# First layer norms on rows instead of columns, and most text turned inside the first attention's start

### What does this kernel compute?

```python
# x: 16 images 3x96x96, txt: 16 x 128 x 256;  36 patches + 128 text tokens = 164 tokens per batch
def _L0_tok_ref(x, g1, b1, W_mlp, b_mlp, g2, b2):
    x = patches(x)                                  # 16 x 36 x 768
    x = layer_norm(x, g1, b1)                       # eps -1e-05
    x = jnp.einsum('bnp,pd->bnd', x, W_mlp) + b_mlp # 768 -> 256
    return layer_norm(x, g2, b2)
h = _L0_tok_ref(x, ...)
h = jnp.concatenate([h, txt], axis=1)
h = h + _L0_attn_ref(_layernorm(h), ...)   # 16 heads of 16, q and k normalised per head, softmax
h = h + _L0_ffn_ref(_layernorm(h), ...)    # silu(gate) * up, hidden 768
h = h + _L1_attn_ref(_layernorm(h), ...)   # own layer norm, scores clipped to +-10
h = h + _L1_ffn_ref(_layernorm(h), ...)    # gelu, hidden 1024, binarised weights
```

### What does the change do?

The second and the first attention's layer norm of image tokens are made on rows of 96 (patch rows on partitions), with row statistics, and the results are turned into columns. Text rows get statistics on rows too; batches 0 to 3 are done in the first stage, and batches 4 to 15 are normalised and turned inside the first attention's start, where also the plain text is turned (it is needed later, at the residual). Fills of the stacked buffers move from GpSimd to VectorE, or ahead. A third of the patch normalisation and half of the scaling after the turn move to ScalarE. The second tile's root goes to GpSimd, and its rescaling stands behind the sixth group of maxima. The load of the first feed-forward's weights moves behind tile 0 of the attention, and their turning by one tile.

```diff
+            def dve_stats(self, v):
+                for b in range(self.b0, self.b9):
+                    v.bn_stats(row_stats[:, b, 0, :], tx[:, b, :]).then_inc(self.s["stats"], 1)
+                for b in range(self.b0, self.b9):
+                    v.wait_ge(self.s["stats"], b - self.b0 + 1)
+                    v.bn_aggr(row_mv[:, b, :], row_stats[:, b, :, :]).then_inc(self.s["mv"], 1)
+
+            def dve_root(self, v):
+                s, w = self.s, slice(self.b0, self.b9)
+                v.wait_ge(s["mv"], self.b9 - self.b0)
+                v.tensor_scalar(row_ve[:, w], row_mv[:, w, 1], -0.5, -0.5 * EPS, ALU.mult, ALU.add).then_inc(s["ve"], 1)
+                v.wait_ge(s["ve"], 1)
+                root_guess(v, row_ve[:, w], row_rs[:, w], s["root"])
+                root_steps(v, True, row_ve[:, w], row_rs[:, w], row_t[:, w], s["root"], 0)
+                v.wait_ge(s["root"], ROOT_DVE - 1)
+                v.scalar_tensor_tensor(out=row_nb[:, w], in0=row_mv[:, w, 0], scalar=-1.0, in1=row_rs[:, w],
+                                       op0=ALU.mult, op1=ALU.mult).then_inc(s["nb"], 1)
+
+            def act_normal(self, act, b):
+                act.wait_ge(self.s["nb"], 1)
+                act.activation(self.normal[:, b - self.b0, :], tx[:, b, :], ACT.Identity, scale=row_rs[:, b:b + 1],
+                               bias=row_nb[:, b:b + 1]).then_inc(self.s["normal"], 1)
+
+            def turn(self, pe, b, rows_of, u):
+                for x in range(2):
+                    for c in range(KD):
+                        m = pe.transpose(bank[b][:, (x * KD + c) * P:(x * KD + c + 1) * P], rows_of(2 * u + x)[:, c * P:(c + 1) * P], ident[:, :])
+                return m
+
+            def pe_turn(self, pe, u):
+                n = u - self.b0 // 2
+                pe.wait_ge(self.s["normal"], 2 * n + 2)
+                b = self.banks[n % len(self.banks)]
+                claim(pe, b, self.s["low"], n + 1)
+                self.turn(pe, b, lambda b: self.normal[:, b - self.b0, :], u).then_inc(self.s["turn"], 1)
+
+            def act_high(self, act, u):
+                n = u - self.b0 // 2
+                act.wait_ge(self.s["turn"], n + 1)
+                src = bank[self.banks[n % len(self.banks)]][:, :].rearrange("p (b c t) -> p b c t", b=2, c=KD)
+                act.activation(text_of(xh, u), src, ACT.Copy).then_inc(self.s["high"], 1)
+
+            def dve_low(self, v, u):
+                n = u - self.b0 // 2
+                v.wait_ge(self.s["high"], n + 1)
+                src = bank[self.banks[n % len(self.banks)]][:, :].rearrange("p (b c t) -> p b c t", b=2, c=KD)
+                v.tensor_tensor(text_of(xl, u), src, text_of(xh, u), ALU.subtract).then_inc(self.s["low"], 1)
+
+            def pe_plain(self, pe, u):
+                claim(pe, u % 2, self.s["plain"], u + 1)
+                self.turn(pe, u % 2, lambda b: tx[:, b, :], u).then_inc(self.s["pturn"], 1)
+
+            def act_plain(self, act, u):
+                act.wait_ge(self.s["pturn"], u + 1)
+                act.activation(text_of(hT, u), bank[u % 2][:, :].rearrange("p (b c t) -> p b c t", b=2, c=KD), ACT.Copy).then_inc(self.s["plain"], 1)
...
-                for par in range(2):
-                    for buf, r0, r9 in ((qs[par][0], 32, 64), (qs[par][0], 64, P), (qs[par][1], 0, 64), (qs[par][1], 96, P),
-                                        (ks[par], 32, 64)):
...
-                        p.memset(buf[r0:r9, :, :].bitcast(I32), 0).then_inc(s["zero_q"], 1)
...
-                    p.memset(ks[par][96:P, :, :], 1.0).then_inc(s["zero_q"], 1)
...
-                p.memset(vp[1][:, :, :, :, :, :], 1.0).then_inc(s["zero_q"], 1)
...
-                for q in range(NT):
-                    lns[q].pool_lo(p, q)
+                for par in range(2):
+                    p.memset(ks[par][:, :, :].bitcast(I32), 0).then_inc(s["zero_q"], 1)
...
+                    p.memset(ks[par][96:P, :, :], 1.0).then_inc(s["zero_q"], 1)
...
+                p.wait_ge(s["xnv"], GW)
+                p.memset(vp[1][:, :, :, :, :, :], 1.0).then_inc(s["zero_q"], 1)
...
+                for par in range(2):
+                    for hh in range(2):
+                        v.memset(qs[par][hh][:, :, :].bitcast(I32), 0).then_inc(s["zero_v"], 1)
+                v.memset(vp[0][:, :, :, :, :, :], 1.0).then_inc(s["zero_v"], 1)
...
+                    for c in range(2):
                         m = v.tensor_scalar(xn0[:, w, c, :, :], xs[:, c, :, w, :], mv[:, w, 0:1], rs0[:, w:w + 1],
                                             ALU.subtract, ALU.mult)
-                    m.then_inc(s["xn"], 1)
+                    m.then_inc(s["xnv"], 1)
...
+                v.wait_ge(s["txt_in"], 16)
+                first_rows.dve_stats(v)
+                first_rows.dve_root(v)
...
+                    three, ws = slice(3 * g, 3 * g + 3), range(3 * g, 3 * g + 3)
+                    for w in ws:
+                        v.wait_ge(s["mlp"], w + 1)
+                        v.tensor_tensor(hrow[:, w, :], bank[4 + w % 3][0:BH, 0:D], row_vec[:, 0, :], ALU.add).then_inc(s["hb"], 1)
+                    for w in ws:
+                        v.wait_ge(s["hb"], w + 1)
+                        v.bn_stats(stats2[:, w, 0, :], hrow[:, w, :]).then_inc(s["st2"], 1)
+                    for w in ws:
+                        v.wait_ge(s["st2"], w + 1)
+                        v.bn_aggr(mv2[:, w, :], stats2[:, w, :, :]).then_inc(s["mv2"], 1)
+                    for w in ws:
+                        v.wait_ge(s["mv2"], w + 1)
+                        v.scalar_tensor_tensor(out=trow[:, w, :], in0=hrow[:, w, :], scalar=mv2[:, w, 0:1], in1=row_vec[:, 1, :],
+                                               op0=ALU.subtract, op1=ALU.mult).then_inc(s["ta"], 1)
+                    v.wait_ge(s["sd2"], g + 1)
+                    v.reciprocal(rs2[:, three], sd2[:, three]).then_inc(s["rs2"], 1)
+                    v.wait_ge(s["rs2"], g + 1)
+                    for w in ws:
+                        v.wait_ge(s["ta"], w + 1)
+                        v.scalar_tensor_tensor(out=hrow[:, w, :], in0=trow[:, w, :], scalar=rs2[:, w:w + 1], in1=row_vec[:, 2, :],
+                                               op0=ALU.mult, op1=ALU.add).then_inc(s["hr"], 1)
+                    for w in ws:
+                        v.wait_ge(s["hr"], w + 1)
+                        v.bn_stats(stats3[:, w, 0, :], hrow[:, w, :]).then_inc(s["st3"], 1)
+                    for w in ws:
+                        v.wait_ge(s["st3"], w + 1)
+                        v.bn_aggr(mv3[:, w, :], stats3[:, w, :, :]).then_inc(s["mv3"], 1)
+                    v.wait_ge(s["mv3"], 3 * g + 3)
+                    v.tensor_scalar(ve3[:, three], mv3[:, three, 1], -0.5, -0.5 * EPS, ALU.mult, ALU.add).then_inc(s["ve3"], 1)
+                    v.wait_ge(s["ve3"], g + 1)
+                    root_guess(v, ve3[:, three], rs3[:, three], s[f"root{g}"])
+                    root_steps(v, True, ve3[:, three], rs3[:, three], t3[:, three], s[f"root{g}"], 0)
+                    v.wait_ge(s[f"root{g}"], ROOT_DVE - 1)
+                    v.scalar_tensor_tensor(out=nb3[:, three], in0=mv3[:, three, 0], scalar=-1.0, in1=rs3[:, three],
+                                           op0=ALU.mult, op1=ALU.mult).then_inc(s["nb3"], 1)
+                    if g == 0:
+                        first_rows.dve_low(v, 0)
+                first_rows.dve_low(v, 1)
...
-                for q in range(NT):
-                    lns[q].dve_center(v, q)
-                for q in range(NT):
-                    lns[q].dve_ve(v, q)
-                v.wait_ge(lns[0].s["ln_ve"], NT)
-
-                ve, rstd = (x[:, :, :].rearrange("p q j -> p (q j)") for x in spread)
-                root_guess(v, ve, rstd, lns[0].s["ln_root"])
-                root_steps(v, True, ve, rstd, places[NT + 3].rearrange("p c t -> p (c t)"), lns[0].s["ln_root"], 0)
-                v.wait_ge(lns[0].s["ln_root"], ROOT_DVE - 1)
-                for q in range(NT + 1):
-                    if q < NT:
-                        widen(v, lns[q].w["wide"][:, 0, :, :], lns[q].w["rstd"]).then_inc(lns[0].s["ln_root"], 1)
-                    if q:
-                        lns[q - 1].dve_scale(v, q - 1)
+                for g in range(2):
+                    for c in range(KD):
+                        v.wait_ge(s["ih"], 2 * g + c + 1)
+                        v.tensor_tensor(image_of(xl, c, g), by_patch(image_bank(g, c)), image_of(xh, c, g), ALU.subtract).then_inc(s["il"], 1)
...
+                for w in range(GW):
+                    a.activation(xn0[:, w, 2, :, :], xs[:, 2, :, w, :], ACT.Identity, scale=rs0[:, w:w + 1], bias=nb0[:, w:w + 1]).then_inc(s["xna"], 1)
...
+                def root(g):
+                    a.wait_ge(s["mv2"], 3 * g + 3)
+                    a.activation(sd2[:, 3 * g:3 * g + 3], mv2[:, 3 * g:3 * g + 3, 1], ACT.Sqrt, bias=eps_tok[0:BH, 0:1]).then_inc(s["sd2"], 1)
+
```

(233 more changed lines are left out.)

160 lines of the change are left out of this document (48 added, 112 removed).

### What does the profiler show before the change?

How to read it: one execution, slowest core, us unless ns; L and a number is a source line. 1 busy time by engine, 2 the same in 40 slices (tenths; PEclk the granted TensorE clock), 3 DMA queues, 4 the chain that set the end, 5 groups by cost and what they waited for, 6 DMA issues and landing times.

```text
span 993.6 us, 19173 instructions
## 1 busy us (share of the span) xinstructions
PE 789.4 (79%) x6984; PEld 480.2 (48%) x6984; DVE 674.7 (68%) x1536; ACT 504.4 (51%) x1066; POOL 396.3 (40%) x625
## 2 busy tenths in 40 slices
PE   0665668898788888887799897687799888979896
PEld 0443234554454545543465575353455455435564
DVE  7856555766768667574367667868877888886443
ACT  1212343556466465545444465365676675555554
POOL 9400531345355543321435456222342333235653
PEclk9987587799999999767799899696977997589998
DMA  8000243034041340400000016251453134000111
GB/s 231 1 0 1 96 75 63 15 57 104 9 70 29 42 70 2 69 2 1 1 1 2 1 45 114 92 84 41 69 82 56 46 65 55 2 1 15 28 29 42
DMA packets 65342, 44.91 MB, mean 45 GB/s; under 512 B 10368, under 2 KB 63936, under 8 KB 65248
## 3 DMA queue, kind: packets, MB, share of 16 engines
q1 hardware_dynamic: 65248, 43.68, 21.9%
HBM read 30.05 MB, written 13.43 MB: 44 GB/s over the span
## 4 chain that ended last, share of the span: by engine, by line
PE 39%; DVE 24%; issue 10%; ACT 7%; POOL 5%; SPq 1%; DMA 1%; POOLq 0%; DVEq 0%; ACTq 0%
PE bank L815 6%; DVE rden L1006 6%; PE bank L799 5%; PE bank L724 5%; DVE pr L995 4%; POOL r L1584 4%; PE bank L1282 4%; PE bank L758 3%; PE bank L778 3%; PE bank L836 3%; DVE nd L1003 3%; PE bank L246 2%; DVE rown L1008 2%; PE bank L743 2%; PE bank L1297 2%
## 5 line engine op out<-in xcount | busy, mean ns | idle before, releaser
L799 PE MATMUL bank<-qs,ks 114*128 114x164 f16 (+1 forms) x1024 | 160.8, 262 | 29.5 <-ACT pr L891 17.8
L815 PE MATMUL bank<-pr,vp 82*32 82x164 f32 x2048 | 143.5, 358 | 12.7 <-ACT pr L894 12.4
L969 DVE TENSOR_REDUCE mx<-bank 82x3 f32<-82x492 f32 (+1 forms) x192 | 113.3, 605 | 52.9 <-PE bank L758 51.7
L891 ACT ACTIVATE pr<-bank 82x328 f32<-82x328 f32 x256 | 106.1, 437 | 63.2 <-PE bank L799 61.1
L799 PEld LDWEIGHTS bank<-qs,ks 114*128 114x128 f16 (+1 forms) x1024 | 85.8, 106 | 104.5 <-ACT pr L891 32.4
L995 DVE TENSOR_SCALAR pr<-bank 82x328 f32<-82x328 f32 x256 | 112.7, 487 | 34.1 <-PE bank L799 33.9
L1045 POOL TENSOR_TENSOR ol<-on,oh 128x164 f16<-128x164 f32 x64 | 31.8, 497 | 210.5 <-ACT oh L928 210.5
L894 ACT ACTIVATE pr<-pr 82x1312 f32<-82x1312 f32 x64 | 83.0, 1297 | 40.2 <-DVE pr L995 39.7
L758 PE MATMUL bank<-ks,qs 112*128 112x164 f16 x512 | 74.5, 254 | 17.4 <-DVE mx L969 15.9
L1006 DVE RECIPROCAL rden<-nd 128x164 f32<-128x164 f32 x64 | 75.4, 1178 | 2.2
L1039 POOL TENSOR_TENSOR qkl<-qc,qkh 128x328 f16<-128x328 f32 x64 | 51.7, 808 | 61.9 <-ACT qkh L882 60.9
(11 more groups left out here) (242 smaller groups left out, 1678.3 us busy)
## 6 DMA issues: line engine op xcount, KB each, us to landing
qs<-bounce SPq DMA_DIRECT2D x112, 82.0 KB, 3.3
ks<-bounce SPq DMA_DIRECT2D x112, 82.0 KB, 4.0
bounce<-qkh SPq DMA_DIRECT2D x32, 164.0 KB, 2.2
bounce<-qkl SPq DMA_DIRECT2D x32, 164.0 KB, 2.8
out<-r SPq DMA_DIRECT2D x8, 320.0 KB
tx<-in_txt SPq DMA_DIRECT2D x4, 512.0 KB, 5.8
r<-in_L_ffn_w SPq DMA_DIRECT2D x2, 1024.0 KB, 6.8
xs<-in_x SPq DMA_DIRECT2D x3, 576.0 KB, 7.6
```

Of the source, the lines that this page charges most:

```text
L799: m = pe.matmul(self.expb[g % self.ER][:, kt * S:(kt + 1) * S], ks_flat[par][0:self.KX, k0:k0 + P], qs[par][hh][0:self.KX, c * JJ + jj, bb ...
L815: m = pe.matmul(self.avb[c][32 * jj:32 * jj + 32, hh * S:(hh + 1) * S], vp[par][:, bb, kt, c * JJ + jj, hh, :], pr[:, t % PR, jj, kt * S:( ...
L891: act.activation(pr[:, t % PR, jj, :], self.expb[g % self.ER][0:SH, 0:T], ACT.Exp, scale=DH ** -0.5).then_inc(s["ex"], 1)
L969: v.tensor_reduce(mx[:, bb, qt, 8 * hh + p0:8 * hh + p0 + n], self.maxb[u % 2][0:SH, 0:n * S].rearrange("p (h k) -> p h k", h=n), AX.X, AL ...
```

### How long did it take before?

| what | before |
|---|---|
| median of 3 runs | 994.47 us |
| the profiled execution | 995.42 us |
| its span on the core | 993.6 us |
| busy PE / PEld / DVE / ACT / POOL | 789.4 / 480.2 / 674.7 / 504.4 / 396.3 us |
| mean granted TensorE clock | 0.875 of full speed |

### What happened to the run time?

The kernel now needs 4.1% less time.

The changed kernel takes 953.0 us (median of 4 runs, 951.05 to 954.32) against 994.49 us (now four runs of the kernel before): a ratio of 0.9592 over all runs, 95% interval 0.9566 to 0.9618. The profiled execution took 953.06 us.

The account below looks back on a forecast made before the run. The prediction took the first stage to be a serial chain led by VectorE, not limited by TensorE throughput. 994.5 - 53 (stage) + 8 (attention's start) gave about 950 us, range 936 to 966.

Parts of the forecast that it names:

- The stage's end: First stage, up to the attention's first matmul: ends near 63 us instead of 115.99, 53 us less.
- The patch normalisation: First stage, VectorE: 20.6 us falls to about 7, with a third on ScalarE and GpSimd's fills moved earlier.
- The projection: First stage: 36 products of 256 columns instead of 24 of 288, about 16 us, ending near 44 us.
- The row chain: Second strip group: some 25 vector steps take about 10 us; scaling, turning and splitting behind it 5 more.
- The rival: Every row step costs 1.217 us and text falls wholly on the path: near 1000 us; no separate chance given.
- The attention's start: First matmul to first scores: 8 us charged, as first maxima's rows queue behind the second tile's queries.
- mostly wait: Between 115.99 and 159.93 us engines mostly wait for a root chain and transfers, hiding much added text work.
- The added work: Twelve text batches behind the stage: some 12 us each of VectorE and ScalarE, 10 us of TensorE.
- The steady attention: The attention's steady part: should not change.

### Why was the prediction right, and where its steps were not?

The main cause: the norms on rows replace the column norms. With the row form of the norms and all else of the change taken back in the first stage but small parts, the stage ended at 86.3 us and not 116.0: 29.7 of the 56.0 us that it lost, and 0.9707 of the whole time. The small parts (fills of the query buffers in half as many steps, ScalarE's function table loaded ahead) are what differs ahead of the norms; the patch normalisation ended at 32.3 us instead of 36.6, and they were not tried one by one. The 25.4 us behind that are the row form's. ScalarE's shares made 3.0 us more, the fills out of the way 8.3, the moved text 15.0; with the 29.7 they add up to the 56.0. The whole got 42.6 us of span, as the attention's start (from its first matmul to its first scores) took 8.5 us back and its first tile (from there to the first residual update) 4.7.

- **The time.** Forecast 950 us, range 936 to 966; measured 953.0.
- **The stage's end.** Forecast near 63 us; the first matmul behind it came at 60.0. The forecast's own steps end at 59 us (the projection at 44, 10 for the row chain, 5 behind it), so 4 us of the 63 belong to no step. The work was done at 58.9 us, and the attention began 1.1 us later. The column norms, 45.8 us from 70.18 to 115.99 us, go altogether, as said: no kernel with rows has them.
- **The patch normalisation.** It was to fall from 20.6 to about 7 us, because each step ran beside GpSimd's fills. It took 3.96 us. With the fills put back beside it, its steps took 1.351 us in the median, not 0.403, and the stage ended 8.4 us later. The reason was right, the size too cautious. The Trainium skill (SBUF — State Buffer, Terms) says that VectorE and GpSimd share a port pair, held for a whole instruction while the other blocks. The trace agrees: with the fills put back, the longest step, 3.478 us, spans three fills that follow one another from 14.16 to 17.62 us and ends 0.14 us behind them, and the next one, 2.45 us, ends 0.14 us behind the fill of 2.31 us that starts with it.
- **The projection.** Forecast about 16 us, from 28 to near 44; it took 8.49 and 7.98 us and ended at 44.3. Scaling 11.8 us by products and columns was enough for the work. The end is luck in part: the projection began at 25.6 us and paused for 2.2 us between its halves.
- **The row chain.** Forecast about 10 us and 5 behind it; from 44.6 to 53.0 us, 8.4, and then to 58.9, 5.9. The rival, row steps at the contended 1.217 us that give the whole gain back, did not come: they took 0.36 to 0.42 us. (The forecast put this rival near 1000 us; its 60 steps alone come to that, and its 35 us of text would stand on top.)
- **The attention's start.** Forecast 8 us more, measured 8.5, but the step that was to cause it failed: the rows of the first maxima were to "stand in the queue behind the second tile's queries". They were issued at 108.46 us, right after the copy that makes them (108.20 us, 0.24 us long), and the queries' last piece had been issued at 106.55 us. What ends last there is work of TensorE, VectorE and ScalarE: the first maxima start 34.8 us into the attention instead of 31.1, behind the turning of text, and the second tile's rescaling, 3.9 us of matmuls, now stands among the maxima. With all text back in the stage the start took 46.0 us and not 52.5, so 6.5 us are the text's. The other 2.1 us are there without the text too: in that kernel the first maxima start 28.8 us into the attention, sooner than before, but the rescaling among them holds the chain for 4.5 us. That the engines "mostly wait" here was misread as well: before the change TensorE was busy for 29.3 of the 43.9 us and VectorE for 22.4, and only ScalarE, with 14.0, mostly waited. The added work was near its forecast (12 us each of VectorE and ScalarE, 10 of TensorE): 10.8 (with the second tile's root gone from VectorE), 13.5 and 7.2 us. So the size was right, in part by luck.
- **The steady attention.** That it "should not change" failed in the first tile: 61.6 us for 56.9. The change moves the load of the feed-forward weights behind this tile, and the prediction gave that no price. The 2.3 MB are issued at 149.17 us, ahead of the next tile's stacked rows, whose last piece needs 7.68 us to land, and TensorE waits 5.2 us. With the load issued behind tile 1's rows, at 117.72 us, the tile took 56.9 us again, and the whole 944.55 us. Of the 8.1 us of span that this gained, 4.7 are this tile's, and 3.7 lie in the later tiles (0.3 went to the start). Two kernels with the load left late gained as much there, 3.3 and 3.9 us, so only the 4.7 are the load's. In other pairs the tile's price differs: it took 61.1 to 64.1 us in the three kernels with the load there, 54.5 to 57.7 in the four without.

The misses nearly cancelled, which is luck: 3 us more from the stage, 0.5 more in the start, 4.7 lost in the tile.

### What carries over to other kernels?

When a norm has to be followed by a turn, make its statistics on the side where a row is one instruction and the root works on a few numbers, and turn the result; here that was worth 25.4 us of a stage of 116.0. Read what a kernel's engines do beside each other before moving work to another engine: the fills beside VectorE cost 8.4 us of the stage, nearly three times the 3.0 us that the share given to ScalarE was worth. When a bulk load is moved, price it at its new place in the queue: ask which small transfer is issued right behind it, and who waits for that.

### What did the runs show of the hardware?

A vector step of 96x256 float32 from SBUF to SBUF took 0.403 us alone and 1.351 us in the median, 3.478 us at most, while GpSimd filled buffers. The row statistics do not suffer in that way: 18 of them over 256 numbers took 5.90 us in the changed kernel, 0.328 us each, from 10.07 us on, while GpSimd filled from 10.26 to 17.4 us.

From the first to the last residual update the attention took 282.9 us in the changed kernel, 279.0 to 280.5 us in the five other kernels with norms on rows, and 282.5 us in the kernel before. The granted clock of the first 80 us does not sort them: it was 0.96 and 0.92 in the changed kernel, 0.91 and 0.91 in the one that took 280.5 us, and 1.00 and 1.00 in the kernel before; 1.00 is the level of 2.4 GHz, a lower mean has spells at 1.2. Where the changed kernel falls 3.7 us behind the kernel with the weights loaded earlier, 1.1 us come with a longer wait of TensorE for a transfer (2.1 and not 1.0 us) and the rest in the low spells right behind it. TensorE had also waited 5.2 us for a transfer in the tile ahead, but two of the other kernels wait there too, 4.7 and 5.6 us, so that wait alone doesn't set these spells; what does was not tried.
